# Waits on a semaphore already set, at the head of TensorE's program

## The chip, the cores and the metric

The kernel runs on one core of a Trainium2 chip. The metric is the time of one execution on the device, in microseconds (us), as the median of several runs.

## The reference

An audio tower turns 960 tokens (64 sequences of 15 patches, each 1,024 numbers) into rows of 512: an embedding between two layer norms, a linear attention, and a mixture of eight experts of which each token uses one. All is float32.

```python
h = tok(x)                                  # layer norm, x @ W (1024x512), layer norm
h = h + attn(_layernorm(h))                 # elu+1 feature maps, 16 heads, over 15 patches
# experts, with capacity 1.25 * 960 / 8 = 150 rows each
top1 = jnp.argmax(logits, axis=-1)
dispatch = jnp.einsum('tec,th->ech', sec_mask, tokens)
hmid = jax.nn.gelu(jnp.einsum('ech,ehi->eci', dispatch, wi), approximate=False)   # 512 -> 2048
eout = jnp.einsum('eci,eih->ech', hmid, wo)                                       # 2048 -> 512
out = jnp.einsum('tec,ech->th', combine_weights, eout)
```

## The kernel before

Each engine has a program of its own, and semaphores order them. Up to about 203 us the front (embedding, attention, routing) runs by a fixed list of steps, in tiles of 120 tokens. Then the eight experts follow. For each, TensorE computes the hidden layer of all 150 slots (128 float32 matmuls and weight loads, as float32 products come out as two of each), turns the rows of the next expert, and multiplies the first 128 slots by the second weight in three partial products of rounded halves (48 matmuls). The other 22 slots, the rest rows, take 128 more matmuls, which stand under a condition: an expert with at most 128 tokens jumps over them. In this run experts 0, 1, 2, 3 and 6 jump, and experts 4, 5 and 7 do not (counted from 0). The semaphore `z_set` is set by GpSimd's first memset.

Of the kernel before, what the change touches and what calls it, by code (L numbers as in the profile page):

```python
# [163 lines left out]
    return order  # L164

CO_SEL = 0
CO_MASK = CO_SEL + P
# [29 lines left out]
def audio_tower(nc, x, w_tok, cols, first, g2b2b, wq, wk, wv, wo, gate, wi, wout, consts, out):  # L199
# [3 lines left out]
    with ExitStack() as ctx:  # L203
# [3 lines left out]
        def sem(name):  # L207
            return ctx.enter_context(nc.semaphore(name))
# [116 lines left out]
        z_out, z_set = sem("z_out"), sem("z_set")  # L325
# [669 lines left out]
        def _(pe):  # L995
# [19 lines left out]
            def embed_half(t, b):  # L1015
# [3 lines left out]
                    ins = mm3(ps_p[0:TT, bank["embed", t]], of(xT, every, k), of(wtok, every, k), k == 0, k == KX - 1)  # L1019
                return ins  # L1020

            for step, i in schedule:
                if step == "bias":

# [261 lines left out]
```

## Time and profile before

| what | us |
|---|---|
| median of 3 runs | 455.39 (455.04 to 456.87) |
| the profiled execution: its own time | 454.98 |
| its span in the profile | 453.2 |
| TensorE matmuls busy | 431.5 (95%), 3,284 matmuls and as many weight loads |
| VectorE, ScalarE, GpSimd busy | 258.3, 219.8, 94.7 |
| GpSimd's memset that sets `z_set` | 0.74 to 2.12 |
| expert stage on TensorE | 203.3 to 445.6 |
| fetches of instructions, queue 8 | 31 packets, 0.51 MB |
| of them from 232 to 238, 238 to 244, 244 to 260, 262 to 266 | 1, 1, 0, 1 |

Times of events are counted from the start of the span, which leaves out a little of the execution. An idle time put down to "issue" is one in which an engine waited for nothing that the profile shows. The granted clock is a share of TensorE's full speed.

### The profile page before, as it was taken

What the parts mean: (1) busy time and instruction counts of PE and PEld (TensorE: products, weight loads), DVE (VectorE), ACT (ScalarE), POOL (GpSimd) and SP (SyncE); (2) the same over time, 40 slices, a digit from 0 to 9 for tenths busy, and PEclk for the clock granted to TensorE, in tenths of its full rate; (3) what the DMA queues carried; (4) which work ended last, traced back from release to release, by engine and by line L of the source; (5) the groups of instructions that cost most, each with busy time, mean ns of one, the idle gap of its engine ahead of it and who ended that gap; (6) DMA issues with size and microseconds to landing.
All of it is one profiled execution on the core that took longest, in us unless ns stands there. A gap on an engine that the chain in (4) does not pass through costs nothing.

```text
span 453.2 us, 8116 instructions
## 1 busy us (share of the span) xinstructions
PE 431.5 (95%) x3284; PEld 369.5 (82%) x3284; DVE 258.3 (57%) x558; ACT 219.8 (48%) x367; POOL 94.7 (21%) x91
## 2 busy tenths in 40 slices
PE   1999999999999999999999979999999999999993
PEld 1568878877788687899889779898897998998972
DVE  3778984378553878872653732836437146255370
ACT  4777666444354432354643714737337155354470
POOL 1089832132001000052100460030300300201001
PEclk9999999999999999999999989999999999999998
DMA  7875180000000009994999999999897696830000
GB/s 257 266 215 159 18 250 1 0 0 2 1 1 0 2 13 405 390 368 119 345 404 390 409 396 344 407 404 390 320 387 278 235 340 250 309 120 20 1 0 29
DMA packets 46303, 93.41 MB, mean 206 GB/s; under 512 B 3442, under 2 KB 3588, under 8 KB 46261
## 3 DMA queue, kind: packets, MB, share of 16 engines
q1 hardware_dynamic: 42679, 84.49, 51.9%
q0 software_dynamic: 2592, 6.47, 4.4%
q10 hardware_dynamic: 990, 1.84, 1.3%
q8 instruction: 31, 0.51, 0.4%
q14 instruction: 11, 0.09, 0.1%
HBM read 82.57 MB, written 10.99 MB: 206 GB/s over the span
## 4 chain that ended last, share of the span: by engine, by line
PE 94%; DMA 1%; issue 1%; DVE 1%; ACT 1%; POOL 0%; SPq 0%; ACTq 0%; POOLq 0%
PE ps_s L997 35%; PE ps_p L997 32%; PE ps_t L997 23%; PE ps_t L1052 2%; DMA raw<-in_w_tok 1%; PE ps_t L1151 1%; PE ps_p L1206 1%; PE ps_t L1066 1%; DVE wout_lo L743 1%; ACT xt L581 0%; POOL out L563 0%; ACT wtok_hi L588 0%; ACT wout_hi L694 0%; DVE hm_lo L743 0%; DVE xTe L926 0%
## 5 line engine op out<-in xcount | busy, mean ns | idle before, releaser
L997 PE MATMUL ps_s<-xTe,ring 128*128 128x150 f32 x1024 | 136.4, 293 | 3.4 <-issue 2.7
L997 PEld LDWEIGHTS ps_s<-xTe,ring 128*128 128x128 f32 x1024 | 133.4, 191 | 6.0 <-issue 6.0
L743 DVE TENSOR_TENSOR wout_lo<-ring,wout_hi 128x512 fp32r<-128x512 f32 x128 | 84.3, 689 | 24.3 <-ACT wout_hi L694 23.9
L694 ACT ACTIVATE wout_hi<-ring 128x512 fp32r<-128x512 f32 x128 | 78.6, 626 | 9.5 <-PE ps_t L997 3.4
L704 ACT ACTIVATE hmT<-ps_s 128x600 f32<-128x600 f32 x32 | 21.5, 671 | 107.4 <-PE ps_s L997 107.4
L743 DVE TENSOR_TENSOR hm_lo<-hmT,hm_hi 128x512 fp32r<-128x512 f32 x32 | 22.1, 691 | 78.5 <-ACT hm_hi L698 78.5
L997 PE MATMUL ps_t<-wout_hi,hm_hi 128*128 128x512 f32 x128 | 51.7, 404 | 0.5 <-DVE wout_lo L743 0.5
L997 PE MATMUL ps_t<-wout_lo,hm_hi 128*128 128x512 f32 x128 | 50.0, 391 | 0.0
L997 PE MATMUL ps_t<-wout_hi,hm_lo 128*128 128x512 f32 x128 | 49.9, 390 | 0.0
L558 POOL DMA_INDIRECT out<-eorow,to_idx x8 | 8.1, 1015 | 147.3 <-DVE eorow L966 73.9
L997 PEld LDWEIGHTS ps_t<-wout_hi,hm_hi 128*128 128x128 f32 x128 | 24.0, 188 | 8.6 <-DVE wout_lo L743 3.4
L997 PEld LDWEIGHTS ps_t<-wout_hi,hm_lo 128*128 128x128 f32 x128 | 24.0, 188 | 5.1
L997 PEld LDWEIGHTS ps_t<-wout_lo,hm_hi 128*128 128x128 f32 x128 | 24.0, 188 | 4.2
L997 PE MATMUL ps_p<-wtok_hi,xT_hi 128*120 128x512 f32 x64 | 26.1, 408 | 0.0
L997 PE MATMUL ps_p<-wtok_lo,xT_hi 128*120 128x512 f32 x64 | 25.2, 394 | 0.0
L997 PE MATMUL ps_p<-wtok_hi,xT_lo 128*120 128x512 f32 x64 | 25.2, 393 | 0.0
L698 ACT ACTIVATE hm_hi<-hmT 128x512 fp32r<-128x512 f32 x32 | 20.0, 626 | 2.0 <-DMA xs_rows<-rows,dst_idx 1.2
L527 POOL DMA_INDIRECT xs_rows<-rows,dst_idx x8 | 8.1, 1012 | 53.2 <-issue 44.1
L811 DVE TENSOR_TENSOR ssb<-ps_s,cst 120x480 f32<-120x480 f32 x32 | 19.0, 650 | 0.3 <-issue 0.3
L514 POOL TENSOR_TENSOR kq<-qT,ksum 128x480 f32<-128x480 f32 x8 | 8.1, 1008 | 51.7 <-DVE qT L787 38.4
L1052 PE MATMUL ps_t<-fst,xt 120*128 120x120 f32 x64 | 9.1, 283 | 10.2 <-ACT xt L581 10.2
L1052 PEld LDWEIGHTS ps_t<-fst,xt 120*128 120x128 f32 x64 | 7.9, 151 | 11.8 <-issue 10.7
(168 smaller groups left out, 715.9 us busy)
## 6 DMA issues: line engine op xcount, KB each, us to landing
ring<-in_wi SPq DMA_DIRECT2D x32, 1024.0 KB, 14.1
ring<-in_wout SPq DMA_DIRECT2D x32, 1024.0 KB, 14.2
xt<-in_x SPq DMA_DIRECT2D x8, 480.0 KB, 4.3
xs_rows<-vsb SPq DMA_DIRECT2D x8, 301.2 KB, 5.1
raw<-in_w_tok SPq DMA_DIRECT2D x4, 512.0 KB, 7.0
out<-h SPq DMA_DIRECT2D x8, 240.0 KB
h_rows<-h SPq DMA_DIRECT2D x8, 240.0 KB
xrow<-xs_rows ACTq DMA_DIRECT2D x6, 300.0 KB, 7.2
```

The lines of the kernel that those rows point to most:

```text
L514: nc.gpsimd.tensor_tensor(per(kqs[g][:, m]), per(qTs[g][:, m]), ksum[:, i].unsqueeze(2).to_broadcast([P, HT // NPATCH, NPATCH]), ALU.mult) ...
L527: pool.indirect_dma_start(out=xs_dram, out_offset=bass.IndirectOffsetOnAxis(ap=dst_idx[:, i:i + 1], axis=0), in_=rows[:, i], in_offset=Non ...
L558: pool.indirect_dma_start(out=out, out_offset=bass.IndirectOffsetOnAxis(ap=to_idx[:, e:e + 1], axis=0), in_=eorow[:, q], in_offset=None, b ...
L694: nc.scalar.activation(wouts[0][:, n % WB], ring[s][:, n % 4], ACT.Copy).then_inc(wo_hi, 1)
L698: nc.scalar.activation(hms[0][:, 4 * j:4 * j + 4], hmT[:, 4 * j:4 * j + 4, 0:P], ACT.Copy).then_inc(hm_hi, 1)
L704: nc.scalar.activation(hmT[:, 4 * j:4 * j + 4].rearrange("p (b k) t -> p b (k t)", b=2), ps_h[j % 2][:, :, 0:2 * CAP], ACT.Gelu).then_inc( ...
L743: return nc.vector.tensor_tensor(lo, src, hi.bitcast(F32), ALU.subtract)
L811: nc.vector.tensor_tensor(ssb[:, h].rearrange("p (m t) -> p m t", m=KC), ps_s[0:TT, h, 0:HT].rearrange("p (m t) -> p m t", m=KC), mask, AL ...
L997: return nc.tensor.matmul(o, a, b, start=first, stop=last, **kw)
L1052: ins = nc.tensor.transpose(ps_t[:, bank_t[step, i], k * TT:(k + 1) * TT], xt[:, i // 2 % 2, c * P:(c + 1) * P], ident[0:TT, 0:TT])
L1066: ins = nc.tensor.transpose(ps_t[:, bank_t[step, i], k * TT:(k + 1) * TT], an[:, k * P:(k + 1) * P], ident[0:TT, 0:TT])
L1151: ins = nc.tensor.transpose(ps_t[:, bank_t[step, i], k * TT:(k + 1) * TT], h2[:, i, k * P:(k + 1) * P], ident[0:TT, 0:TT])
```

## The change

TensorE's program gets, ahead of its first step, 120 calls that wait for `z_set` to be at least 1. Nothing else is changed: the same work follows in the same order.

```diff
+FILL = 120
+
 CO_SEL = 0
...
                     ins = mm3(ps_p[0:TT, bank["embed", t]], of(xT, every, k), of(wtok, every, k), k == 0, k == KX - 1)
                 return ins
+
+            for _ in range(FILL):
+                pe.wait_ge(z_set, 1)
 
             for step, i in schedule:
```

## Rows read from the trace of the kernel before

**Rows 1.** Chain that ended last: start us, us, what; TensorE's start and two experts' starts.

```profile
10.20 1.83 PE ps_t L1052 x8
...
260.63 2.88 PE ps_s L997 x21
263.51 2.35 issue
...
321.42 3.23 PE ps_s L997 x24
324.65 0.32 issue
```

**Rows 2.** Busy by stretch after the first stop; behind GpSimd's: clock, DMA share, GB/s.

```profile
265.86:267.50 1.64, 1.64 (x9) 1.64 (x10) 0.00 (x0) 0.00 (x0) 1.33 (x2) 0.70 1.07 420
267.50:270.00 2.50, 2.50 (x12) 2.50 (x12) 0.20 (x1) 1.53 (x3) 1.89 (x3) 0.52 1.05 406
```

**Rows 3.** DMA from 262 to 266 us, instruction queue: packets, MB, share of 16 engines.

```profile
q8 instruction: 1, 0.02, 1.6%
```

## The prediction

> In the experts' stage TensorE sets the end: the chain runs through it from 203 to 445 us. After rows are finished, each expert either runs its rest rows or jumps over 128 matmuls with their weight loads. Twice the engine stopped soon after such a jump, for nothing that another engine owed: 2.35 us after 21 matmuls of the third expert, 0.32 us after 24 of the fifth [rows 1]. [...]
## The result, and the profile after

The changed kernel took 459.1 us (455.9 to 460.6, 18 runs), the kernel before, in the same comparison, 455.38 us (454.12 to 459.03, 18 runs). The ratio is 1.0063, with a 95% interval of 1.0043 to 1.0084; the medians by themselves are 0.8% apart. The profiled execution is one of the longer ones: 460.6 us, with a span of 458.7 against 453.2 before.

The head of the page after, and its queue of instruction fetches. The instruction count of the first line was 8,116 before, so the 120 calls are 60 instructions:

```profile
span 458.7 us, 8176 instructions
PE 433.8 (95%) x3284; PEld 371.5 (81%) x3284; DVE 258.4 (56%) x558; ACT 219.7 (48%) x367; POOL 94.8 (21%) x91
...
q8 instruction: 31, 0.51, 0.4%
```

The chain that ended last, after (start us, us, what), at TensorE's start and around the third and fifth expert. It answers to [rows 1]:

```profile
10.23 1.83 PE ps_t L1059 x8
...
261.82 3.06 issue
264.88 10.09 PE ps_s L999 x64
...
323.10 2.68 issue
325.78 10.09 PE ps_s L999 x64
```

TensorE starts at 10.23 us against 10.20, so the waits cost nothing there. The two stops of before stood behind 21 and 24 matmuls of an expert. Now they stand ahead of its first matmul, where the jump is, and the 64 matmuls behind each run without a further stop, but in 10.09 us.

The trace also records the instruction that jumps, once per expert. Its durations in ns (smallest, median, largest), before and then after:

```profile
L1249 PEldq COMPARE_BRANCH  x8: 65/313/360, 231.2 to 441.1; - x8
L1256 PEldq COMPARE_BRANCH  x8: 65/327/3497, 232.3 to 446.6; - x8
```

An expert that runs its rest rows, and so does not jump, spends 0.07 us on it; a jump took 0.31 to 0.36 us before. After, the jumps into the third and the fifth expert took 3.50 and 3.14 us: there the jump itself was held.

Busy time by stretch, after. The columns are TensorE's matmuls and weight loads, VectorE, ScalarE, GpSimd, then the granted clock, the DMA share and GB/s. It answers to [rows 2]:

```profile
264.88:267.00 2.12, 2.12 (x11) 2.12 (x12) 1.02 (x3) 0.00 (x0) 1.51 (x3) 0.64 1.05 408
267.00:269.00 2.00, 2.00 (x10) 2.00 (x10) 0.58 (x1) 0.00 (x0) 1.70 (x2) 0.53 1.07 415
...
325.78:328.00 2.22, 2.22 (x13) 2.22 (x14) 0.95 (x2) 0.00 (x0) 0.51 (x1) 0.75 0.36 108
328.00:330.00 2.00, 2.00 (x10) 2.00 (x9) 0.00 (x0) 0.00 (x0) 1.48 (x2) 0.50 0.96 323
```

```profile
q8 instruction: 1, 0.02, 5.9%
```

The difference, from the chains: the time from the end of one expert to the end of the next one's first 64 matmuls.

| expert (first is 1) | before | after |
|---|---|---|
| 2 | 8.55 | 8.62 |
| 3 | 12.66 | 13.15 |
| 4 | 8.29 | 8.30 |
| 5 | 8.93 | 12.77 |
| sum | 38.43 | 42.84 |

That is 4.41 us. The whole stage of the experts, from its first matmul to its last, went from 242.03 to 246.46 us, 4.43 more, so these four places hold all of it. The other 1.1 us of the spans' difference was lost ahead of the experts (they start at 204.39 in place of 203.28), most of it between 12 and 16 us.

### The profile page after: what moved, and what is told of

Read it like the earlier page. It is cut to its first block, busy times and chain, and to the rows that moved or that the text cites. A ratio compares the mean times of both kernels' runs of the same rounds, so it can differ in the third digit from the quotient of the medians.

```text
span 458.7 us, 8176 instructions
## 1 busy us (share of the span) xinstructions
PE 433.8 (95%) x3284; PEld 371.5 (81%) x3284; DVE 258.4 (56%) x558; ACT 219.7 (48%) x367; POOL 94.8 (21%) x91
## 4 chain that ended last, share of the span: by engine, by line
PE 94%; issue 2%; DMA 1%; DVE 1%; ACT 1%; POOL 0%; SPq 0%; ACTq 0%; POOLq 0%
PE ps_s L999 35%; PE ps_p L999 31%; PE ps_t L999 23%; PE ps_t L1059 2%; DMA raw<-in_w_tok 1%; PE ps_t L1158 1%; PE ps_p L1213 1%; PE ps_t L1073 1%; DVE wout_lo L745 1%; ACT xt L583 0%; POOL out L565 0%; ACT wtok_hi L590 0%; ACT wout_hi L696 0%; DVE hm_lo L745 0%; DVE xTe L928 0%
## 5 line engine op out<-in xcount | busy, mean ns | idle before, releaser
L999 PEld LDWEIGHTS ps_s<-xTe,ring 128*128 128x128 f32 x1024 | 134.9, 193 | 8.9 <-issue 8.9
```

The costliest lines, as they stand in the source:

```text
L999: return nc.tensor.matmul(o, a, b, start=first, stop=last, **kw)
```

## The experiments

Each kernel was timed beside the kernel before on the same chip. "Stage" is the time from the first matmul of the experts to the last.

### calls180: 90 instructions at the head

```diff
-FILL = 120
+FILL = 180
```

> The 180 calls give 90 instructions at the head, so every jump lies 90 instructions later than in the kernel before. Theory (one block of about 256 instructions is fetched ahead, and what counts is where a jump lies between two borders): the jumps after the second and the fourth expert now leave a block that was entered about 45 instructions earlier, 5 us at 0.114 us each, and a fetch takes about 4.5; those after the first and third land 80 instructions ahead of a border, again 5 us. So no stop, or one of under 0.5 us, no fall of the granted clock behind it, and 451 to 452.5 us: faster than the kernel before although it has half as many waits again as the changed one. Rival A (the waits themselves cost, each the same): 3.7 us for 60 becomes 5.6 us for 90, 461 us. Rival B (any shift of the text disturbs the transfers, wherever it lands): 458 to 460 us, with stops of 2 to 3 us in the third and fifth expert.

Measured: 453.78 us (10 runs) against 455.03, ratio 0.9972 (0.9954 to 0.9989). From the chain of this kernel:

```profile
10.12 1.88 issue
12.01 1.83 PE ps_t L1059 x8
...
233.41 5.10 PE ps_s L999 x38
238.51 0.30 issue
...
262.90 0.26 issue
...
319.89 0.24 issue
```

Its jumps:

```profile
L1256 PEldq COMPARE_BRANCH  x8: 65/327/701, 232.9 to 439.3; - x8
```

No stop is longer than 0.3 us, and the stage takes 238.57 us, 7.9 less than with 60 waits. The short one in the second expert comes after 38 matmuls, 76 instructions, where a border was expected 80 behind the landing. The jumps into the third and the fifth expert took 0.70 us each, some 0.35 more than the others, which points to fetches that were only just late (the table at the kernel with 75 instructions shows them). The total missed its range of 451 to 452.5 us, since 90 waits end too late for TensorE's first operands: 1.88 us of idle time for nothing at the start. Rivals A and B fall: more waits are faster, and not any shift brings the stops.

### calls240: 120 instructions at the head

```diff
-FILL = 120
+FILL = 240
```

> The 240 calls give 120 instructions at the head. Theory: no stop in the third and fifth expert (their jumps leave a block entered 75 instructions before, 8.5 us), but now the jumps after the first and third expert land 49 and 55 instructions ahead of a border, 3.2 and 3.6 us at the pace there, against a fetch of 4.5 to 5.5: stops of 1 to 2.3 us about 25 matmuls into the second and fourth expert, each with a fall of the granted clock if it is long enough, and none in the eighth or one under 0.5 us. Time 454 to 458 us. Rival A (the waits themselves cost): 7.4 us more than before, 463 us, with the stops still in the third and fifth expert. Rival B (any shift disturbs the transfers): stops in the third and fifth expert, 458 to 460 us.

Measured: 459.74 us (4 runs) against 455.03, ratio 1.01 (1.0083 to 1.0117). From its chain:

```profile
9.82 5.41 issue
15.24 1.83 PE ps_t L1059 x8
...
236.55 3.18 PE ps_s L999 x23
239.73 2.20 issue
241.94 5.41 PE ps_s L999 x41
...
267.82 8.32 PE ps_s L999 x64
...
296.02 3.43 PE ps_s L999 x26
299.45 1.80 issue
301.25 5.02 PE ps_s L999 x38
...
326.20 8.28 PE ps_s L999 x64
```

The stops have moved to the second and fourth expert, 23 and 26 matmuls behind the jump, and the third, the fifth and the eighth have none. This is the theory's main forecast, and neither rival's. The total is over its range of 454 to 458 us for one reason: the start at 15.24 us, 5 us late. The stage itself takes 241.39 us. The two kernels' starts give the price of a wait: (15.24 - 12.01) / 30 = 0.108 us for each of the instructions that hold two of the calls. Sixty of them from 2.3 us end near 8.8, ahead of the first operands.

The clock stayed full behind the stop of 2.20 us, in the stretches of this kernel:

```profile
239.73:241.94 2.21, 0.01 (x2) 0.00 (x1) 0.00 (x0) 0.00 (x0) 0.00 (x0) 1.00 1.04 391
241.94:244.00 2.06, 2.06 (x17) 2.06 (x17) 0.00 (x0) 0.68 (x2) 0.00 (x0) 1.00 1.05 407
```

### nojump0: no waits and no jumps

```diff
-                tokens = pe.value_load(counts[0:1, e:e + 1], min_val=0, max_val=TOKENS)
...
-                with pe.If(tokens > P):
+                if e in (4, 5, 7):
                     for n in range(BLOCKS):
```

with `FILL = 0`. The load of the token count goes with the condition, so what is left out is the load, the check and the jump.

> No waits at the head, and no jumps: the rest rows of experts 4, 5 and 7 stand in the text without a condition, and the code for those of the other experts is left out, so that for these inputs the same matmuls run. Theory: with straight text the next block is always there in time, both stops of the kernel before (2.35 and 0.32 us) and the fall of the clock behind the first (about 1.7 us) are gone: 450.5 to 452 us. Rival (the stops come from elsewhere, as from transfers or from the operands of the third expert): they stay, and the time stays near 455.

Measured: 449.48 us (4 runs) against 455.03, ratio 0.9862 (0.9843 to 0.9881), and a stage of 236.26 us. TensorE's early matmuls and the first 64 of experts 2 to 5 in its chain:

```profile
11.83 3.57 PE ps_s L999 x16
...
232.29 8.19 PE ps_s L999 x64
...
260.95 8.19 PE ps_s L999 x64
...
289.03 8.19 PE ps_s L999 x64
...
317.15 8.19 PE ps_s L999 x64
```

No stop anywhere, so the stops need the jumps. The time is 1 us below its range of 450.5 to 452: a jump without a stop also costs 0.1 to 0.4 us (8.55 and 8.29 in the table above, against 8.19). The page counts fewer fetches:

```profile
q8 instruction: 26, 0.43, 0.4%
```

Five bodies of 256 instructions are gone, and five fetches: about 256 instructions a fetch.

### nojump120: 60 waits and no jumps

The same kernel with `FILL = 120`.

> The same kernel without jumps, with the 120 calls (60 instructions) at the head. Theory: the waits run in the 10.2 us in which TensorE has no operands, and without a jump a shift of the text moves nothing: the same time as without the 120 calls, 450.5 to 452 us, apart by less than 0.5 us. Rival A (the waits themselves cost): 3 to 4 us more than without them. If the 0.8 us that the changed kernel lost between 12 and 16 us comes from the waits, it is seen here as 0.8 us.

Measured: 449.04 us (4 runs), ratio 0.986 (0.9844 to 0.9877), and again a stage of 236.26 us. From its chain:

```profile
9.32 1.83 PE ps_t L1059 x8
11.15 3.42 PE ps_s L999 x16
...
231.35 8.19 PE ps_s L999 x64
...
260.01 8.19 PE ps_s L999 x64
```

Both kernels are faster than their range. Without jumps the 60 waits change nothing clear of noise (449.04 against 449.48). Rival A falls once more. The 16 matmuls at the start, 3.57 us in the changed kernel, take 3.42 us here and 3.57 without any waits, so the loss between 12 and 16 us is not the waits'.

### calls150: 75 instructions at the head

```diff
-FILL = 120
+FILL = 150
```

> The 150 calls give 75 instructions at the head, which by the 0.108 us each that the kernels with 180 and 240 calls showed end at about 10.4 us, 0.2 us late. Theory: against the changed kernel the jumps after the second and the fourth expert leave a block that was entered 15 instructions earlier still, 1.7 us at 0.114 us each, so the stops of 3.06 and 2.68 us shrink by as much, to about 1.35 and 1.0 us, and too short for the clock to fall behind them; nothing stops in the second and fourth expert. From the first matmul of the experts to the last 239.5 to 241 us against 246.5 for the changed kernel, and 453 to 455.5 us in all. Rival (a jump into a block that is not there pays a whole fetch, wherever it comes from): stops of 2.5 to 3 us again, and 458 to 460 us.

Measured: 455.04 us (10 runs) against 455.88, ratio 0.9981 (0.9963 to 1.0), no clear difference, and inside its range. The stage took 242.16 us, over its range by 1.2. From the chain:

```profile
10.38 1.83 PE ps_t L1059 x8
...
260.85 0.25 issue
261.10 8.43 PE ps_s L999 x64
...
317.66 2.88 issue
320.54 10.09 PE ps_s L999 x64
```

The two stops were to shrink alike. One all but vanished, the other was 2.88 us. Half of the forecast failed, because it took a fetch as lasting equally long. Where the late fetches begin in the traces, in slices of 0.1 us, shows what did happen:

| kernel, expert | jump | fetch begins | TensorE goes on |
|---|---|---|---|
| before, 3 | 260.6 | 263.5 to 263.6 | 265.86 |
| before, 5 | 321.4 | 322.7 to 322.8 | 324.97 |
| 60 waits, 3 | 261.8 | 262.3 to 262.4 | 264.88 |
| 60 waits, 5 | 323.1 | 323.3 to 323.4 | 325.78 |
| 75 waits, 3 | 260.9 | 258.6 to 258.7 | 261.10 |
| 75 waits, 5 | 317.7 | 318.0 to 318.1 | 320.54 |
| 90 waits, 2 | 233.3 | 236.4 to 236.5 | 238.81 |
| 90 waits, 3 | 262.9 | 260.6 to 260.7 | 263.16 |
| 90 waits, 5 | 319.9 | 317.5 to 317.6 | 320.12 |
| 120 waits, 2 | 236.4 | 239.5 to 239.6 | 241.94 |
| 120 waits, 4 | 296.0 | 299.0 to 299.1 | 301.25 |

Each time TensorE goes on 2.2 to 2.5 us after the packet began, which is 1.3 to 1.6 us after its end. What differs is how long it takes until the packet begins. From when it can have been asked for (at the jump, or at the border crossed before it) until TensorE goes on it is an estimated 3.6 to 6 us; the crossing is placed by the 21 and 24 matmuls of the kernel before, 42 and 48 instructions, at 0.116 us for one (48 matmuls and their loads in 11.14 us). With 75 waits the third expert's packet began 2.2 us ahead of the jump, and TensorE went on 2.5 us after it, as in the long stops: this fetch was only just late. The fifth's began 0.4 us behind the jump. The rival, that a jump pays a whole fetch, is not borne out by the third expert and would fit the fifth. Why that fetch began late no run shows.

### calls120_again: the changed kernel, a second profile

> The changed kernel once more, for a second profile. Theory: stops of 2.5 to 3.3 us at the first matmul of the third and of the fifth expert, with no matmul of theirs ahead of it. What may differ from the first profile is the loss between 12 and 16 us, which a kernel without the waits also showed, and the granted clock behind the stops: those would account for the spread of 4.7 us over its runs. If the front loses its 0.8 us again, it belongs to the change after all.

One execution, 458.55 us, span 456.8, stage 246.03 us. From its chain:

```profile
11.83 2.57 PE ps_s L999 x16
...
260.25 2.80 issue
263.05 9.79 PE ps_s L999 x64
...
320.94 2.84 issue
323.79 10.09 PE ps_s L999 x64
```

Both stops are where they were. The loss between 12 and 16 us is gone: these 16 matmuls took 2.57 us against 3.57 in the first profile, and the kernel with neither waits nor jumps had 3.57 as well. So it is not the change's. What brings it was not tried. The rest of the spread over the runs stays open.

## Why the prediction was right, and which of its sizes were off

The prediction was 459.5 us (454.0 to 462.5), slower by over 0.5%; measured were 459.1 us against 455.4, a ratio of 1.0063 (1.0043 to 1.0084), so it is slower, and by over 0.5% most likely, as the interval reaches a little below that. The mechanism is the one that was forecast; the two stops were mis-sized, one too long and one too short, and that their errors partly cancel is luck.

The main cause of the longer time is where TensorE's jumps over the rest rows land, relative to the borders of the 256-instruction blocks in which its program is fetched. With 60 waits at its head (the 120 calls come out as 60 instructions), the jumps after the second and fourth expert leave a block that was entered only some 15 instructions earlier, and go into the next one, which has not arrived: its fetch begins at 262.4 us, behind a jump at 261.8, and the instruction that jumps takes 3.50 us where 0.31 to 0.36 is usual. TensorE stands 3.06 and 2.68 us, in place of 2.35 and 0.32, and its clock falls behind both stops in place of one. In the profiles that is 4.4 us more in the experts' stage, all of it at these places. Three measurements tie it to the landings. With the conditions and their jumps taken out of the program the stage takes 236.26 us, both with the 60 waits and without them. With 90 waits no stop is over 0.3 us and the kernel takes 453.8 us. With 120 waits the stops stand in the second and fourth expert, 23 and 26 matmuls behind the jump.

Point by point:

- *The 120 calls are about 60 instructions.* Right: the page counts 8,176 against 8,116.
- *They run in idle time and cost nothing.* Right, but closer than it was put. One instruction of this kind, which holds two of the calls, takes 0.108 us (from kernels with 90 and 120 of them), so 60 end near 8.8 us, and TensorE starts at 10.23 against 10.20. Ninety started it at 12.01.
- *About 256 instructions arrive per fetch.* Right: without five bodies of 256 instructions there are 26 fetches, not 31. Without jumps TensorE's 3,284 matmuls and as many weight loads went with 26 fetches, some 253 of them to each. A packet holds some 16.5 KB by both counts (0.51 MB in 31, 0.43 MB in 26).
- *Only the next block is fetched ahead.* It explains where each stop stands in the kernels with 0, 60, 75, 90 and 120 waits, and the one in front of the first matmul above all: the jump goes only one block on, and its fetch begins at 262.4 us, behind a jump at 261.8. It is inferred, as the traces do not say which block a packet holds. What they show is when: the packets of the stops 21, 24, 23 and 26 matmuls behind a landing began 1.3 to 3.1 us after the jump (263.5 behind 260.6, 322.7 behind 321.4, 239.5 behind 236.4, 299.0 behind 296.0; the first two without waits, the others with 120). A stop of 2.35 us before a border less than 50 instructions behind a landing speaks against several blocks held ahead.
- *The two bad landings lie 45 to 50 instructions before a border, and with 60 waits some 15 behind one.* By the 21 and 24 matmuls, each with its weight load, it is 42 and 48, so 18 and 12 behind. It changes nothing in the argument.
- *The old stops vanish.* Right: none behind the 21st or 24th matmul.
- *The new stops are 3.9 and 2.3 us, 3.5 us more than the old ones together.* They measured 3.06 and 2.68, 3.1 us more. The step took the times of two old fetches (5.5 and 3.7 us) as belonging to the experts. They do not: from asking to going on it was 4.1 to 5.8 us at the third expert and 3.6 to 6.0 at the fifth, from one kernel to the next (an estimate, counted from the jump or from the border crossed ahead of it). With 75 waits one of the two stops was down to 0.25 us and the other was 2.88 us.
- *The clock's loss behind the third expert stays, and the fifth's stop may add 1.7 us.* Right in the profiles: the granted clock was 0.64 and then 0.53 behind the first, 0.75 and 0.50 behind the second, and 64 matmuls took 10.09 us where 8.43 is usual at the full clock behind a jump, 1.66 us each.
- *4 to 5 us in sum.* 4.4 in the stage by the profiles; 3.7 between the medians. A second profile of the changed kernel has 4.0 us. The other 1.1 us of the first profile's span, ahead of the experts, was not the change's, as a kernel without waits and jumps lost the same microsecond at 12 to 16 us.
- *Were several blocks held ahead, 451.5 us.* It did not happen, and no run bears it out. (Without 2.35, 0.32 and 1.7 us the sum would be 451.0.)

## What to carry to other kernels

A taken jump has a price that depends on where it lies in its engine's program: in these runs the instruction took 0.31 to 0.36 us where it met its block, and up to 3.50 us where it did not. When an engine stops for nothing behind a jump, count the instructions from there to the stop, and look for a fetch of instructions that begins shortly ahead of it or in it (here 2.2 to 2.5 us before TensorE went on). The duration of the instruction that jumps tells it too: 3.50 us in place of some 0.33. Padding moves the stop, for better or worse: here 60, 75, 90 and 120 idle instructions at the head gave experts' stages of 246.5, 242.2, 238.6 and 241.4 us, against 242.0 without. In whole times the best of them, 90, brought only 0.3%, 453.8 us against 455.0, as it delayed the start. It is a fragile gain, as every later edit of the program shifts it again. Where the jump can be left out, that is worth more: straight text took 449.5 us, 1.4% less than the kernel before, though here only because the experts with rest rows were known.

## What was not expected of the hardware

- TensorE went on 2.2 to 2.5 us after the packet of a late fetch had begun (262.4 us, then 264.88; 318.0, then 320.54), though the packet took only about 1 us (0.94 at 262.4). What varied was when the packet began.
- The granted clock fell behind stops of 2.35, 2.68, 2.80, 2.84, 2.88 and 3.06 us, and stayed at 1.00 behind those of 2.20 and 1.80 us. It was back at full after 2.8 to 4.5 us of work (263.05 to 265.86 in the second profile, 325.78 to 330.31 in the first), at a loss of 1.4 to 1.9 us each. So the prices of a stop do not rise evenly in these runs: the one of 2.20 us cost 2.4 in all, the one of 2.35 cost 4.2 (first 64 matmuls with the stop, against 8.43 us).
- Two calls that wait for a semaphore long set came out as one instruction (8,176 instructions with 120 calls, 8,116 with none), and it takes TensorE 0.108 us, so 90 such instructions take nearly 10 us.
- A jump that meets its block in time still costs 0.1 to 0.4 us of matmul time (8.29 and 8.55 us for an expert's first 64 matmuls, 8.19 without jumps); the instruction itself takes 0.31 to 0.36 us, and 0.07 where it does not jump.
